# W_proj with 32 more columns for the centred block sum of fc2, x's part of it in steps on GpSimd, and a new order of the tail

## The diff under test

z is linear in y, so the centred block sum of the projection's part is made by TensorE itself: the host gives fc2 as a block matrix and W_proj transposed, VectorE subtracts fc2's mean, and a side product "m" gives 32 more columns of W_proj. x's part of z is made by GpSimd, one instruction a step from step 18 on. In the tail centring, block multiplication and block sum are gone. The way back is a product with proj2 as a block matrix, 384 columns for each tile, and one VectorE addition. The last head's result is also copied into attn_t for tiles 2 to 7, tiles 0 and 1 get their middle product as two more shares and their last group's product ahead of the last values; two banks serve the projection and four the hidden layer; w_qkv lies in another order in memory.

```diff
...
-TILE_BANKS = (0, 1, 2)
-Z_BANK, H_BANKS, P_BANK, E_BANKS = 4, (5, 6, 7), 3, (2, 0)
-PAIRS, HIDDEN = FB // 2, 8
+TILE_BANKS = (0, 2)
+Z_BANK, H_BANKS, P_BANK = 4, (1, 5, 6, 7), 3
+PAIRS, HIDDEN = FB // 2, 12
+WIDE = DIM + KRON
+BY_HAND = 2
...
+    ("lse", 0, 0, (8,)), ("q", 1, 0, over(8, 4)), ("m", 0, 0, (11,)), ("q", 1, 1, over(12, 4)), ("logit", 1, 0, (16,)), ("lse", 1, 0, (17,)),
...
+    ("proj", 2, 0, (99, 100)), ("proj", 2, 1, (101, 102)),
 ]
+CENTRE_AT = 7
+X_PART_AT, X_PART_STEPS = 18, 7
...
-CENTRE, TAKE_Z, TAKE_MLP = (1, 3, 6, 9), (3, 9, 14), (8, 14, 20)
-PROJECT_AT, TURN_AT, BACK_AT = (2, 5), (1, 3, 6, 9, 12, 14), (10, 16, 22)
+TAKE_Z, TAKE_MLP = (4, 9, 15), (8, 14, 20)
+PROJECT_AT, BACK_AT = (3, 5, 8), (11, 17, 23)
+TURN_AT = {5: (2, 3), 10: (4,), 11: (5,), 16: (6,), 17: (7,)}
+OUT_AT = {9: (0, 1, 2), 15: (3, 4, 5), 21: (6, 7, 8)}
...
+def share_of(g):
+    return ((0,), (0, 1), (1,))[g]
...
-        wqkv = sb("wqkv", [P, KC, 3 * DIM])
-        wproj = sb("wproj", [P, KC, DIM])
+        wqkv = sb("wqkv", [P, GROUPS, 3, KC, P])
+        wproj = sb("wproj", [P, KC, WIDE])
...
-        w_last = sb("w_last", [P, DIM])
+        w_last = sb("w_last", [P, WIDE])
...
-        p2_s = sb("p2_s", [P, KIN])
+        p2_s = sb("p2_s", [P, DIM])
+        f2_blocks, f2_sum, f2_mean = sb("f2_blocks", [P, KC, KRON]), sb("f2_sum", [P, 1]), sb("f2_mean", [P, 1])
...
+        x_work = wqkv[:, 0, :, :, :].rearrange("p w k n -> p (w k n)")
+        x_blocks = x_work[:, 0:DIM].rearrange("p (j i) -> p j i", i=KIN)
+        x_halves = x_work[:, DIM:DIM + 6 * KRON].rearrange("p (j i) -> p j i", i=6)
+        x_thirds = x_work[:, DIM + 6 * KRON:DIM + 9 * KRON].rearrange("p (j i) -> p j i", i=3)
+        x_pair = x_work[:, DIM + 9 * KRON:DIM + 10 * KRON]
+        part_s = q_src[:, 0:2 * WIDE].rearrange("p (i c) -> p i c", c=WIDE)
...
+            sp.dma_start(fc1_raw, fc1).then_inc(fc1_in, 16)
+            sp.dma_start(wqkv[:, 0, 2, :, :], w_qkv[:, 0, 2, :, :]).then_inc(qkv_in, 16)
+            sp.dma_start(wqkv[:, 1:GROUPS, :, :, :], w_qkv[:, 1:GROUPS, :, :, :]).then_inc(qkv_in, 16)
+            for dst, src in ((f2_s[:, :], fc2), (f2_blocks[:, :, :], fc2_blocks), (w_proj_t_raw, w_proj_t),
+                             (wproj[:, :, 0:DIM], w_proj), (w_last[:, 0:DIM], w_proj_last), (p1_s[:, :, :], p1),
+                             (p2_s[:, :], p2_blocks)):
                 sp.dma_start(dst, src).then_inc(weights_in, 16)
...
                 sp.wait_ge(av_ev, hd + 1)
+                for c in range(BY_HAND * P // AV_W if hd == HEADS - 1 else 0, AV_PARTS):
+                    sp.dma_start(attn_t[rows_of(hd), hd // HG, c * AV_W:(c + 1) * AV_W],
+                                 o_s[HEAD_DIM * c:HEAD_DIM * (c + 1), hd % 2, :]).then_inc(last_attn[c] if hd == HEADS - 1 else attn_in[hd % 2], 16)
+            def load_last(_):
+                wait_taken(sp, "m", 0, 0)
                 for c in range(AV_PARTS):
-                    sp.dma_start(attn_t[rows_of(hd), hd // HG, c * AV_W:(c + 1) * AV_W],
-                                 o_s[HEAD_DIM * c:HEAD_DIM * (c + 1), hd % 2, :]).then_inc(attn_in[hd % 2], 16)
+                    sp.dma_start(w_last[HEAD_DIM * c:HEAD_DIM * (c + 1), DIM:WIDE],
+                                 wproj[P - HEAD_DIM:P, KC - 1, DIM:WIDE]).then_inc(last_in, 16)
...
+            def x_part(t, n):
+                if t == 0 and n == 0:
+                    wait_taken(pool, "v", 0, 1)
...
+                if n > 0:
+                    pool.wait_ge(x_part_step, (X_PART_STEPS - 1) * t + n)
+                z = y[:, t, DIM:WIDE]
+                if n == 0:
+                    if t > 0:
+                        pool.wait_ge(x_part_ok, t)
+                    pool.tensor_tensor(x_blocks, y[:, t, 0:DIM].rearrange("p (j i) -> p j i", i=KIN),
+                                       f2_s[:, :].unsqueeze(1).broadcast_to([P, KRON, KIN]), ALU.mult).then_inc(x_part_step, 1)
+                elif n == 1:
+                    pool.tensor_tensor(x_halves, x_blocks[:, :, 0:6], x_blocks[:, :, 6:12], ALU.add).then_inc(x_part_step, 1)
+                elif n == 2:
+                    pool.tensor_tensor(x_thirds, x_halves[:, :, 0:3], x_halves[:, :, 3:6], ALU.add).then_inc(x_part_step, 1)
+                elif n == 3:
+                    pool.tensor_tensor(x_pair, x_thirds[:, :, 0], x_thirds[:, :, 1], ALU.add).then_inc(x_part_step, 1)
+                elif n == 4:
+                    pool.tensor_tensor(z, x_pair, x_thirds[:, :, 2], ALU.add).then_inc(x_part_step, 1)
+                elif n == 5:
+                    pool.tensor_tensor(mean_part[:, t:t + 1], x_stats_s[:, t, 6:7], f2_sum[:, :],
+                                       ALU.mult).then_inc(x_part_step, 1)
+                else:
+                    pool.tensor_tensor(z, z, mean_part[:, t:t + 1].broadcast_to([P, KRON]), ALU.subtract).then_inc(x_part_ok, 1)
...
+                if 0 <= s - X_PART_AT < TT * X_PART_STEPS:
+                    x_part(*divmod(s - X_PART_AT, X_PART_STEPS))
                 for what, g, t in turns_at(s):
                     if what == "proj":
                         wait_taken(pool, what, g, t)
+                        pool.wait_ge(x_part_ok, t + 1)
+                        if g == GROUPS - 1:
+                            pool.wait_ge(part_ok, shares().index((0, t)) + 1)
                         pool.tensor_tensor(y[:, t, :], y[:, t, :], part_s[:, shares().index((g, t)) % 2, :],
                                            ALU.add).then_inc(part_ok, 1)
                 for what, g, piece in splits_at(s):
...
             for t in range(TT):
-                pool.wait_ge(y_centred, t + 1)
-                blocks = yw[:, t, :].rearrange("p (j i) -> p j i", i=KIN)
-                pool.tensor_tensor(blocks, blocks, f2_s[:, :].unsqueeze(1).broadcast_to([P, KRON, KIN]),
-                                   ALU.mult).then_inc(yw_ok, 1)
...
-            for c in range(CHUNKS - 1):
-                these = slice(CHUNK * c, CHUNK * (c + 1))
-                pool.wait_ge(e_ok, c + 1)
-                pool.tensor_tensor(y[:, these, :], y[:, these, :], yw[:, these, :], ALU.add).then_inc(out_ok, 1)
-            pool.wait_ge(e_ok, CHUNKS)
-            pool.tensor_tensor(y[:, TT - CHUNK, :], y[:, TT - CHUNK, :], yw[:, TT - CHUNK, :], ALU.add).then_inc(out_ok, 1)
...
-            act.dma_start(wqkv[:, :, 0:P], w_qkv[:, :, 0:P]).then_inc(qk0_in, 16)
-            act.dma_start(wqkv[:, :, DIM:DIM + P], w_qkv[:, :, DIM:DIM + P]).then_inc(qk0_in, 16)
+            act.dma_start(wqkv[:, 0, 0:2, :, :], w_qkv[:, 0, 0:2, :, :]).then_inc(qk0_in, 16)
...
+                elif what == "m":
+                    act.copy(wproj[:, :, DIM:WIDE],
+                             side_ps[:, 0:KC * KRON].rearrange("p (k j) -> p k j", j=KRON)).then_inc(done, 1)
...
-            def centre_y(t):
-                act.wait_ge(y_stat, t + 1)
-                act.activation(yw[:, t, :], y[:, t, :], ACT.Identity, bias=y_stats_s[:, t, 6:7],
-                               scale=-1.0).then_inc(y_centred, 1)
...
                 act.wait_ge(p_mm, (c + 1) * KC)
+                if c == 1:
+                    for part in range(BY_HAND * P // AV_W, AV_PARTS):
+                        act.wait_ge(last_attn[part], 16)
...
-            for t in range(4):
-                centre_y(t)
             take_z(0)
             for q in range(CHUNKS * PAIRS):
                 gelu(q)
-                if q in CENTRE:
-                    centre_y(4 + CENTRE.index(q))
...
                 elif what == "proj":
                     if piece == 0:
-                        pe.wait_ge(weights_in, 16 * 6)
+                        pe.wait_ge(weights_in, 16 * 7)
                         for n in range(2):
-                            pe.wait_ge(attn_in[n], 16 * AV_PARTS * HG // 2 * (g + 1))
-                    i, k = divmod(piece, g + 1)
-                    cols = slice(DIM // 2 * i, DIM // 2 * (i + 1))
+                            pe.wait_ge(attn_in[n], 16 * AV_PARTS * HG // 2 * (share_of(g)[-1] + 1))
+                        wait_taken(pe, "m", 0, 0)
+                    i, n = divmod(piece, len(share_of(g)))
+                    k, cols = share_of(g)[n], slice(WIDE // 2 * i, WIDE // 2 * (i + 1))
                     mm = pe.matmul(side_ps[:, cols], attn_t[:, k, part * P:(part + 1) * P], wproj[:, k, cols],
-                                   start=(k == 0), stop=(k == g))
+                                   start=(n == 0), stop=(k == share_of(g)[-1]))
+                elif what == "m":
+                    pe.wait_ge(weights_in, 16 * 7)
+                    pe.wait_ge(centred_ok, 3)
+                    for d in range(KC):
+                        for k in range(KC):
+                            mm = pe.matmul(side_ps[:, d * KRON:(d + 1) * KRON], w_proj_t_raw[:, k, d * P:(d + 1) * P],
+                                           f2_blocks[:, k, :], start=(k == 0), stop=(k == KC - 1))
...
```

(179 more changed lines are left out.)

34 lines of the change are left out of this document (15 added, 19 removed).

## The computation

```python
def _L0_conv_ref(x, W_qkv, gp_w, t_param, W_proj):     # 12 heads of 32, GP_NUM = 20
    q, k, v = split(x @ W_qkv)                         # x is layer-normed over 384 channels
    attn = softmax(q @ k.T * scale)                    # 1024 x 1024 of each head
    gw = softmax(q @ gp.T / t)                         # 1024 x 20 of each head
    attn = attn * (gw @ gw.T)
    attn = attn / (attn.sum(axis=2, keepdims=True) + 1e-08)   # sum over the queries
    return (attn @ v) @ W_proj

def _L0_ffn_ref(x, c_fc_1, c_fc_2, c_proj_1, c_proj_2):
    w_fc = jnp.kron(c_fc_1, c_fc_2)                    # (1536, 32) kron (1, 12)
    w_proj = jnp.kron(c_proj_1, c_proj_2)              # (32, 1536) kron (12, 1)
    return jax.nn.gelu(x @ w_fc.T, approximate=False) @ w_proj.T

x = x + _L0_conv_ref(_ln_c(x), ...)
out = x + _L0_ffn_ref(_ln_t(x), ...)
```

## The kernel as it stood

| | before |
|---|---|
| measured time, median of 3 | 357.5 us |
| the profiled execution's own time: span of its slowest core | 355.4 us |
| spans of the 8 cores in it | 343.1 to 355.4 us |
| TensorE busy | 332.2 us (93%) |
| VectorE busy | 282.2 us (79%) |
| ScalarE busy | 256.7 us (72%) |
| GpSimd busy | 154.1 us (43%) |
| TensorE's share of the chain that ended last | 81% |

### Its profile

How to read it: one execution, slowest core, us unless ns; L and a number is a source line. 1 busy time by engine, 2 the same in 40 slices (tenths; PEclk the granted TensorE clock), 3 DMA queues, 4 the chain that set the end, 5 groups by cost and what they waited for, 6 DMA issues and landing times.

```text
span 355.4 us, 6062 instructions; the slowest of 8 cores (343.1 to 355.4 us)
## 1 busy us (share of the span) xinstructions
PE 332.2 (93%) x1996; PEld 202.4 (57%) x1996; DVE 282.2 (79%) x512; ACT 256.7 (72%) x401; POOL 154.1 (43%) x322
## 2 busy tenths in 40 slices
PE   0799989999999999999999999999999999899993
PEld 0666866566665666666555656555665544335451
DVE  2846698999889988889999899999999777476343
ACT  1243599888889888887887988899888856434482
POOL 3660502445444622337454354354434454264263
PEclk9999699999999999999999999999999999995597
DMA  6937743041046340700526135070301200000013
GB/s 168 309 114 177 179 90 90 2 98 44 11 92 148 88 100 11 177 16 12 128 59 156 37 70 115 13 179 17 89 18 28 67 13 17 0 0 3 0 44 135
DMA packets 14383, 27.63 MB, mean 78 GB/s; under 512 B 3920, under 2 KB 9104, under 8 KB 14352
## 3 DMA queue, kind: packets, MB, share of 16 engines
q1 hardware_dynamic: 13408, 26.73, 31.0%
q10 hardware_dynamic: 944, 0.52, 0.6%
HBM read 5.25 MB, written 1.57 MB: 19 GB/s over the span
## 4 chain that ended last, share of the span: by engine, by line
PE 81%; DVE 7%; ACT 5%; issue 3%; DMA 3%; POOL 0%; SPq 0%; DVEq 0%; POOLq 0%; ACTq 0%
PE ps L852 16%; PE ps L884 14%; PE ps L871 12%; PE ps L833 11%; PE ps L775 5%; PE ps L783 4%; PE ps L708 3%; ACT neg_s L627 3%; DMA y<-x 3%; PE ps L942 3%; DVE attn L1115 2%; PE ps L954 2%; DVE neg_s L1104 2%; PE ps L807 2%; PE ps L921 2%
## 5 line engine op out<-in xcount | busy, mean ns | idle before, releaser
L627 ACT ACTIVATE neg_s<-neg_s,neg_max 128x1024 f32<-128x1024 f32 x96 | 110.5, 1152 | 36.6 <-DVE neg_s L1104 36.0
L1104 DVE TENSOR_SCALAR_CACHE_REDUCE neg_s<-ps 128x1024 f32<-128x1024 f32 x96 | 116.7, 1219 | 17.9 <-PE ps L833 16.2
L1115 DVE CUSTOM_DVE_ANT_0 attn<-ps,attn 128x1024 f32<-128x1024 f32 x96 | 117.0, 1218 | 10.6 <-ACT attn L611 7.5
L611 ACT ACTIVATE attn<-ps 128x1024 f32<-128x1024 f32 x96 | 97.1, 1011 | 8.2 <-PE ps L852 7.7
L471 POOL TENSOR_TENSOR crec<-csum,minus_one 128x1 f32<-128x1 f32 x96 | 52.6, 548 | 98.4 <-DVE csum L1115 98.2
L871 PE MATMUL ps<-gb_st,ga_st 96*128 96x512 f32 x192 | 70.8, 450 | 1.7 <-DVE csum L1115 1.5
L852 PE MATMUL ps<-q_st,k_st 98*128 98x512 f32 x192 | 70.6, 449 | 0.7 <-ACT attn L611 0.6
L884 PE MATMUL ps<-attn,vc 128*32 128x256 f32 x768 | 61.1, 391 | 1.3 <-POOL vc L480 1.3
L833 PE MATMUL ps<-k_st,q_st 96*128 96x512 f32 x186 | 60.8, 408 | 0.2
L852 PEld LDWEIGHTS ps<-q_st,k_st 98*128 98x128 f32 x192 | 28.7, 188 | 40.0 <-issue 25.9
L833 PEld LDWEIGHTS ps<-k_st,q_st 96*128 96x128 f32 x186 | 34.8, 192 | 8.8 <-DVE neg_s L1104 1.3
(11 more groups left out here) (108 smaller groups left out, 341.6 us busy)
## 6 DMA issues: line engine op xcount, KB each, us to landing
q_st<-q_hi SPq DMA_DIRECT2D x24, 128.0 KB, 2.3
k_st<-k_hi SPq DMA_DIRECT2D x24, 128.0 KB, 2.4
ga_st<-g_hi SPq DMA_DIRECT2D x24, 128.0 KB, 2.3
gb_st<-g_hi SPq DMA_DIRECT2D x24, 128.0 KB, 2.4
y<-x SPq DMA_DIRECT2D x4, 384.0 KB, 8.4
q_st<-q_lo SPq DMA_DIRECT2D x12, 128.0 KB, 2.4
k_st<-k_lo SPq DMA_DIRECT2D x12, 128.0 KB, 2.4
ga_st<-g_lo SPq DMA_DIRECT2D x12, 128.0 KB, 2.3
```

The source lines that it names most:

```text
L611: act.activation(attn[:, j % RING, :], wide(st_bank(j)), ACT.Exp).then_inc(st_exp, 1)
L627: act.activation(neg_s[:, s % COPIES, :], neg_s[:, s % COPIES, :], ACT.Exp, bias=neg_max[:, s:s + 1], scale=-1.0, accum_out=row_sum[:, s:s ...
L1104: dve.tensor_scalar(neg_s[:, s % COPIES, :], wide(s_bank(s)), -1.0, 3.4e38, ALU.mult, ALU.min, accum_out=neg_max[:, s:s + 1]).then_inc(s_m ...
L1115: dve.tensor_tensor_reduce(a, wide(gg_bank(j)), a, 1.0, 1e-8, ALU.mult, ALU.add, csum[:, j:j + 1]).then_inc(a_ok, 1)
```

## Measured

New time over old: 0.9705, so faster.

The kernel after takes 346.81 us, median of five runs, beside 357.5 us for the kernel before; the ratio is 0.9705 (95% interval 0.9678 to 0.9732), so it is 10.7 us faster. The forecast was 355.5 us. Single runs also come out some per cent longer at a lower granted clock on one die's cores, whatever the kernel (359.4 and 366.2 us among the five here), and the ratios are taken without them.

What follows compares the result with a forecast made beforehand. The prediction took TensorE to bound the kernel from fill to drain and again in the tail. Loop +4.8, tail -4.6 and start -0.5 summed to -0.3 us; with -1.7 for the clock it gave 355.5 us, range 346 to 361.

Steps and rivals of the forecast that it cites:

- The loop: From fill to drain, TensorE-bound: two shares 1.7 us, small product 2.5, wider shares 0.6; together +4.8 us.
- The small product: In the loop: W_proj with fc2, nine of 32 columns at 0.32 us at most, 2.5 us.
- GpSimd's instructions for x's part of z: In the loop: the added GpSimd instructions should fit into that engine's idle time; no separate size given.
- The start: At the kernel's start: contiguous weights, an estimate of -0.5 us.
- The six products: In the tail: six products with w_last go, 6 x 0.84 = -5.0 us of TensorE.
- full rows and wider columns: In the tail: full rows and 8% more columns cost 1.7 us of TensorE.
- The other products of tiles 0 and 1 out of the tail: They move into the loop and the wait before the last values, 2 x 1.49 = -3.0 us.
- The way back: In the tail: the way back to tokens grows from 4 x 0.65 to 8 x 0.84 us, +4.1 us.
- The way to z: In the tail: without centring, block multiply and block sum the first chunk is ready sooner; 1 us less waiting.
- The end: Behind the last product: one VectorE addition replaces spreading and adding, -1.4 us.
- The clock: Tail: less TensorE work and a filled wait more likely shorten the slowest core's low-clock stretch than lengthen it; -1.7 us.

## Looking back

### Why the prediction was right in its direction and wrong in its size

The forecast was 355.5 us, 2.0 us faster than before; measured were 346.8 us, 10.7 us faster, at the edge of the stated range of 346 to 361 us. The main cause is the step that drops six small products from the tail. Before, the last head's 32 rows of each token tile had a product of their own, with w_last; now tiles 2 to 7 have them in a product over all 128 rows of attn_t. With these six products put back alone the new kernel took 359.2 us, 12.4 us more, which is the whole gain and 1.7 us over. Of the 12.4 us, 5.4 are the longer tail at full clock, and 7 are clock: with the products 32 rows high three cores ran 17 us of the tail at 1.2 GHz, without them 3.4 us. Their height counts for more than their number: put back over 128 rows they cost 4.0 us (350.9 us), over 32 rows 8.4 us more.

- **The loop, forecast +4.8 us.** It was +3.5 to +4.0 us, cores of like start compared: some cores have a stretch at 1.2 GHz at the start of the loop, too (6.8 or 10.2 us from about 31 to 35 us on). Without it the loop takes 270.7 to 271.3 us before and 274.9 to 275.1 after, with 6.8 us of it 274.5 to 274.8 and 278.0 to 278.2. The small product took 18 records of 0.271 us, at most 2.1 us for 2.5. That GpSimd's instructions for x's part of z would fit was right. These rows of the profile after show it, the third number being the idle time ahead of the group; the same groups had 98.4 and 1.3 us of idle time before:

```profile
L532 POOL TENSOR_TENSOR crec<-csum,minus_one 128x1 f32<-128x1 f32 x96 | 52.6, 548 | 81.4 <-DVE csum L1182 81.3
...
L956 PE MATMUL ps<-attn,vc 128*32 128x256 f32 x768 | 61.1, 391 | 0.2 <-POOL vc L541 0.2
```

  GpSimd's free time fell, and TensorE did not wait for it more.
- **The start, forecast -0.5 us from contiguous weights.** Nothing came of it: the first exponential begins at 32.3 us before and 32.2 us after, as means of eight cores; on the slowest core it is 0.7 us later.
- **The six products, forecast -5.0 us.** About right at full clock: putting them back cost 5.4 us. The forecast took the 0.84 us of the old trace for the price of each product; the reason of it was not seen, though: a 32-row product and the one behind it cost 0.89 and 0.90 us where 128-row products of as many columns cost 0.70; so the products that stayed became cheaper too. The forecast had added 1.7 us for full rows and wider columns instead.
- **The other products of tiles 0 and 1 out of the tail, forecast -3.0 us.** Not tried alone. The hidden layer starts 5.8 us earlier at full clock (7.7 us behind the last values for 13.5), and with the w_last products back 2.2 us of that go; the other 3.6 us are left to this step, the shorter way to z and the new order together.
- **The way back, forecast +4.1 us.** Mis-sized by the same 0.84 us, taken for each of eight full products: the two products of a chunk took 1.29 us in the first two chunks, 1.39 and 1.57 in the others, 5.5 us in all instead of 6.7, against 0.56 to 0.65 us a chunk before; about +3.2 us.
- **The way to z (centring, block multiplication, block sum), forecast -1 us.** Mis-sized, by reading it in the old order of work. There it was worth little: with it left out of the kernel before the tail fell by 1.1 us at full clock, since TensorE's projections filled the time up to the hidden layer. With the projections lightened it is the next bound: put back into the kernel after it cost 5.2 us, some 4.2 of them apart from the clock. The two parts support each other, and their single effects can't be added.
- **The end, forecast -1.4 us.** It was +0.4 us. From the last hidden product to the end it took 7.4 us before and 7.8 us after: two products of the way back and three groups of products with proj1 now stand in a row behind it. Together the tail at full clock fell by 8.3 us, not 4.6.
- **The clock, forecast -1.7 us.** It was -6.3 us, and this is the step that failed: the forecast tied the low stretch to how much work TensorE has in the tail, and had a lighter tail shorten it a little. The stretch depends on which products run. The kernel before with the same products made over 128 rows, which changes neither their number nor their columns, took 351.5 us beside 357.2; and with them over 128 rows in the new kernel the 359.2 us fell to 350.9. Even without any change, the kernel before took 352.8 us in one run in which no core had the long stretch (lowest mean clock 0.979).

The Trainium skill, "TensorE: Matmul & The Clock Gate", section "What's actually happening", says that the gate knows half and full rate and sets it by how busy the array has been. The trace agrees on the two rates: 0.50 and 1.00 in the windows. Busy time alone does not tell the stretches apart, though: in the kernel with the six 32-row products put back TensorE was busy 4.00 of 4.00 us at 0.50 in three windows in a row, and the clock came back only some 17 us after the fall; with the same products over 128 rows it was busy 3.94 and 3.87 of 4.00 us, and the clock came back after 3.4 us. There the measurement decides: the height of the products matters as well.

What stays open: what exactly lets the clock fall and what brings it back. It fell behind the wait for the last values, of 0.49 us (after), or at the short wait ahead of the hidden layer (before), on some cores only, and filling 0.65 us of wait with two products was enough to prevent it on all eight. It came back 0.4 us behind the start of the fourth of the six 32-row products on one core of the new kernel with them put back (two were still to come), and nearly 8 us behind the start of the last on the slowest core of the kernel before, where only two of eight ran in the stretch. And the shares of tiles 0 and 1, the two products ahead of the last values and the fourth bank of the hidden layer were not tried alone.

### What to carry to other kernels

Ask of each stretch at 1.2 GHz which products run in it, before it is put down to chance: with six products over 32 of 128 rows in this tail the clock stayed low for 17 us, where with the same products over 128 rows it was back after 3.4 us, and on the metric of the slowest of eight cores that is paid in nearly every run (the kernel before took 356 us or more in 18 of 19). If such products can't be avoided, filling up the rows, or the short wait ahead of them, was worth 4 to 6 us here. And cost a term in the order of work that the change makes: a chain that hides behind TensorE today (1.1 us) can be the bound (5.2 us) once TensorE's work is cut.

### What the runs showed of the hardware

- A float32 product of 384 columns costs 0.65 us and one of 416 columns 0.70 us behind another over all or nearly all rows, in proportion to the columns, with the weight load (0.19 us) starting 0.35 us ahead of its product. Where a product over 32 rows stands between, it and its successor cost 0.84 (384 columns) or 0.89 and 0.90 us (416), and their loads start only with them. The Trainium skill, "TensorE: Matmul & The Clock Gate", section "The mechanism", has a weight load pulled ahead of running products when its row groups are free of conflict or it goes to the background weight buffer, and in its list lets loads overlap only where the row groups differ. Loads over 96 and 128 rows, which share row groups, ran ahead here, and those into and out of 32 rows did not: the list's rule does not hold in this trace, and the measurement decides.
- Filling rows with other data, without more columns or products, made a kernel 5.8 us faster (357.2 to 351.5 us).
- In the profiled executions the low stretches in the tail ahead of the last Gelu were 3.4, 6.8, 13.7 or 17.1 us long, and cores with and without them stood side by side in one execution: 343.8 and 356.8 us for the same program and the same amount of work, 7.7 of the 13.0 us of them in the tail.
